# GpSimd's order in a two-layer similarity kernel: the rows' first remainder in front of the addition instead of behind it

**Profiler page.** One profiled execution on the slowest core, in us unless ns is written; L12 is line 12 of the kernel. 1 busy time (PEld: TensorE's weight loads), 2 busy tenths in 40 slices (PEclk: granted clock), 3 DMA queues, 4 the chain that ended last, 5 costly groups with the idle time before them and its releaser, 6 DMA issues.

```text
span 993.3 us, 23465 instructions; the slowest of 8 cores (989.3 to 993.3 us)
## 1 busy us (share of the span) xinstructions
PE 853.0 (86%) x9698; PEld 834.2 (84%) x9698; DVE 783.4 (79%) x1084; ACT 732.4 (74%) x1247; POOL 739.1 (74%) x390
## 2 busy tenths in 40 slices
PE   0000499999999999999999889999999999999997
PEld 0000289999999999999999779999999999999996
DVE  4778868988989988988999966676677777777776
ACT  0000089888888888888886369888888889888874
POOL 0000178788988888898888579688888899888887
PEclk9999999999999999999999899999999999999999
DMA  9999402344444555200000002444444444211224
GB/s 277 331 332 333 150 2 88 111 142 154 150 159 165 176 176 175 89 2 1 2 2 2 1 1 89 176 171 170 165 165 166 175 165 166 86 81 78 89 89 175
DMA packets 9897, 129.80 MB, mean 131 GB/s; under 512 B 1216, under 2 KB 1472, under 8 KB 2240
## 3 DMA queue, kind: packets, MB, share of 16 engines
q1 hardware_dynamic: 9792, 128.31, 35.8%
HBM read 74.24 MB, written 54.07 MB: 129 GB/s over the span
## 4 chain that ended last, share of the span: by engine, by line
PE 83%; DMA 10%; DVE 4%; issue 1%; SPq 1%; ACT 1%; POOL 0%; POOLq 0%; DVEq 0%; ACTq 0%
PE num_ps L686 23%; PE t_ps L613 22%; PE s_ps L649 21%; PE den_ps L669 15%; DMA tile<-x_dram 6%; DMA band_c<-bands_c_dram 4%; DVE stats L723 1%; PE t_ps L566 1%; PE num_ps L559 1%; SPq L300 1%; DVE mid L843 0%; DVE den_ps L799 0%; DVE shared L808 0%; PE den_ps L597 0%; DVE extra_scale L745 0%
## 5 line engine op out<-in xcount | busy, mean ns | idle before, releaser
L379 POOL TENSOR_TENSOR tile<-tile,shared 128x960 f32<-128x960 f32 (+1 forms) x129 | 272.6, 2114 | 111.3 <-DVE shared L821 111.3
L387 POOL TENSOR_TENSOR low<-mid 128x1024 bf16<-128x1024 f32 (+3 forms) x131 | 242.9, 1855 | 13.9 <-DVE mid L843 13.9
L686 PE MATMUL num_ps<-band_c,sT 128*128 128x120 f32 (+1 forms) x2048 | 252.4, 277 | 0.0
L613 PE MATMUL t_ps<-band_w,square 128*128 128x130 f32 (+1 forms) x2048 | 250.8, 275 | 1.7 <-DVE mid L843 1.6
L686 PEld LDWEIGHTS num_ps<-band_c,sT 128*128 128x128 f32 (+1 forms) x2048 | 240.1, 193 | 0.1
L613 PEld LDWEIGHTS t_ps<-band_w,square 128*128 128x128 f32 (+1 forms) x2048 | 237.6, 187 | 2.8 <-DVE mid L843 1.8
L843 DVE SCALAR_TENSOR_TENSOR mid<-t_ps,rvar_col,top 128x1024 f32<-128x1024 f32 (+3 forms) x131 | 164.7, 1259 | 82.6 <-ACT top L460 82.3
L460 ACT ACTIVATE top<-t_ps,rvar_col 128x512 bf16<-128x512 f32 (+1 forms) x256 | 174.7, 687 | 64.6 <-PE t_ps L613 50.3
L723 DVE BATCH_NORM_STATS2 stats<-tile 128x6 f32<-128x384 f32 (+3 forms) x357 | 166.7, 522 | 27.5 <-DMA tile<-x_dram 27.5
L799 DVE SCALAR_TENSOR_TENSOR den_ps<-den_ps,shared 128x960 f32<-128x960 f32 (+1 forms) x129 | 143.0, 1109 | 52.0 <-ACT shared L515 50.8
L509 ACT ACTIVATE shared<-den_ps 128x480 f32<-128x480 f32 (+1 forms) x254 | 131.6, 550 | 55.1 <-DVE den_ps L828 55.1
(11 more groups left out here) (69 smaller groups left out, 966.2 us busy)
## 6 DMA issues: line engine op xcount, KB each, us to landing
tile<-x_dram SPq DMA_DIRECT2D x24, 2112.0 KB, 28.0
out_dram<-tile SPq DMA_DIRECT2D x15, 2112.0 KB, 7.1
first_layer_out<-tile SPq DMA_DIRECT2D x9, 2112.0 KB, 14.5
tile<-first_layer_out SPq DMA_DIRECT2D x9, 2112.0 KB, 8.7
tile<-x_dram SPq DMA_DIRECT2D x2, 1056.0 KB, 39.3
out_dram<-tile SPq DMA_DIRECT2D x3, 528.0 KB, 2.7
out_dram<-tile SPq DMA_DIRECT2D x2, 264.0 KB, 2.1
band_w<-bands_w_dram SPq DMA_DIRECT2D x1, 512.0 KB, 38.9
```

Of the source, the lines that this page charges most:

```text
L379: nc.gpsimd.tensor_tensor(rows[:, segs, 0:n], rows[:, segs, 0:n], ratio[:, segs, :], ALU.subtract).then_inc(rows_out, 1)
L387: nc.gpsimd.tensor_tensor(low[q % 2][0:n, bank], mid[q % 2][0:n, bank], top_half(mid[q % 2][0:n, :])[:, bank], ALU.subtract).then_inc(low_ ...
L613: last = nc.tensor.matmul(t_ps[0:n, into:into + WN], square[visit % 2][:, e * BSEG + (2 * b + r) * HALVES + j, 0:n], band_w[:, 1, j, at:at ...
L686: last = nc.tensor.matmul(num_ps[:, b * BANK + s * m:b * BANK + (s + 1) * m], sT[q % 2][0:n, pixels], band_c[0:n, at:at + m], start=(s == ...
```

**Starting point.**

| | us |
|---|---|
| three timed runs, median (lowest to highest) | 993.0 (992.38 to 995.12) |
| the profiled execution | 995.14 |
| its span, slowest core (all cores) | 993.3 (989.3 to 993.3) |
| TensorE matmul busy in it | 853.0 (86%) |
| VectorE busy | 783.4 (79%) |
| GpSimd busy | 739.1 (74%) |
| ScalarE busy | 732.4 (74%) |

**Computes.**

```python
def conv(x):                        # windows (1, 5, 20) over rows, columns, channels
    s = box_sum(x, 2, 5)            # sum over 5 columns, zero-padded
    num = box_sum(s * s, 3, 20)     # its square, summed over 20 channels
    d = box_sum(box_sum(x * x, 2, 5), 3, 20)
    denum = d * norm                # norm: how many columns each window really has
    return nan_to_num(num / denum, nan=1.0)

def gn(v):                          # 32 groups of 12 channels
    m, s = mean(g, (1, 2, 4)), var(g, (1, 2, 4))
    return (g - m) / sqrt(s + 1e-5)
```

**Patch.** GpSimd makes `cut_rows_mid(q+3)` in front of `add_ratio(q)` in each step that has both. Nothing else differs.

```diff
                         if q + 2 < end and in_thirds(q + 2):
                             cut_rows_low(q + 2)
-                        add_ratio(q)
                         if q + 3 < end and in_thirds(q + 3):
                             cut_rows_mid(q + 3)
+                        add_ratio(q)
```

**Forecast.** The first layer was taken to be bound by a weigh, GpSimd, row sums loop, the second by TensorE. Gains of 11.55 (blocks 11 to 51) and 0.45 (53 to 61) gave 993.0 − 12.0 = 981.0 us, range 978.0 to 985.0.

**Outcome.** Run time went down by 1.4%.

The changed kernel took 979.84 us (median of 4 runs, 978.45 to 980.21) against 994.0 us of the kernel before on the same chip (4 runs): a ratio of 0.986, 95% interval 0.984 to 0.987, that is 12.6 to 15.9 us less. In a later comparison it was 979.79 against 991.36, 0.988 (0.986 to 0.989). 981.0 was forecast. In a few executions one die ran slower; those are left out of all comparisons.

A forecast was written before the change was run, and what follows sets the result against it.

The forecast's parts named there:

- The gap and its releaser: First layer, odd blocks' row sums: TensorE idles 0.55 us a pair until GpSimd's `rows_low` ends; the whole gap goes.
- There is no other gap in it: TensorE's first-layer pair of 13.51 us: idle only 0.55 us, in front of the row sums.
- the one that the prediction names: First-layer loop: weigh, four GpSimd steps, row sums, and round again; said to bound that layer.
- The 21 pairs: First layer, row sums of odd blocks 11 to 51: 21 gaps of 0.55 us close, 11.55 us; a pair 12.96.
- What is late next: Three limits held against a 12.96 us pair: the reciprocal's loop, VectorE, and the end of the first layer.
- The reciprocal's loop: First layer, `den` needs the previous block's `refine`: passes by 0.07 us; no loss counted, bound 0.1 a pair.
- VectorE's pair: First layer before the late joins: at most 6.37 us a block, 12.74 a pair, below 12.96.
- 1.2 us of spare time: `rows_low` of block 27 would end near 307.38, while TensorE would want it at 308.62.
- the tail: End of the first layer, joins from block 52: VectorE limits; blocks 53 to 61 gain 0.45 us, block 63 nothing.
- There the removed wait buys only 0.09 a pair: First layer from block 52: VectorE's 6.71 us block makes 13.42 a pair against 13.51; 5 pairs, 0.45 us.
- Contention: Moved GpSimd step beside VectorE's `weigh`, statistics and `whole_den`: no slowdown, 0 us taken; `weigh` stays 1.16.
- The second layer: Bound by TensorE alone, without a gap: gains and loses nothing, pair unchanged at 12.64 us.

The follow-up runs named there:

- the version with PSUM scales: Changed kernel with the far channels' scales (two VectorE instructions before the first layer) taking one operand from PSUM: 976.59 us, 0.985, beside the changed kernel's 979.79.
- the kernel with the second remainder first: Kernel before, with `cut_rows_low` (second remainder) ahead of `cut_low` (low part) at odd steps: 1087.12 us.

**Why the prediction came out as it did.**

**The gap and its releaser: right, but one gap and one loop were missed.** TensorE waited for `rows_low`, and the wait is gone in the kernel with the first layer's order alone and comes back by parts when parts of the step go back. "There is no other gap in it" was wrong by 0.03 us: `den` of the even block waited for the low part, and the loop through it (13.50) bound the kernel at least as tightly as the one that the prediction names (13.49).

**The 21 pairs: right in mechanism, 6% small.** 12.96 was forecast for a pair and 12.93 measured, so 0.58 each instead of 0.55, 12.25 us instead of 11.55. The block in thirds gave just the 0.55 (6.80 to 6.25); the other 0.03 is the wait for the low part.

**What is late next: right for the pairs.** The reciprocal's loop passed as forecast, closely: in the changed kernel `refine` of block 26 ends at 306.27, and `den` of block 27 starts at 306.43. VectorE's pair stayed under TensorE's. But I left out a loop that also lies close, GpSimd's through the row sums: without the first remainder two pairs of it take 25.1 us, against TensorE's 25.86. I gave the second remainder 1.2 us of spare time from the first pair alone, with the addition unhindered; in the steady state the addition waits again for `weigh` (0.72 us in front of the even one, where I had said nearly nothing), and the spare is 0.77.

**The term that failed: the tail.** "There the removed wait buys only 0.09 a pair", and nothing behind block 61: together 0.45, measured 1.90. Two readings were wrong. I took a block in which the trace brackets no idle time of VectorE as VectorE's own cost; the kernel with the change in the tail alone showed 6.65 instead of 6.71, since VectorE still waited for `den` there, by less than the trace brackets. And I took block 61's 9.22 as fixed, without asking why a product of 11 numbers took 2.27 us.

**Contention: right for the moved step, and not thought to its end.** `weigh` takes 1.16 us in the changed kernel too. The Trainium skill, page "SBUF — State Buffer", section "Who interferes with whom", names beside the exempt instructions those that can take the shared port pair, where their operands meet its conditions: copies, casts and products with a scalar. The traces agree three times over: L738, L737 and L745 end within 0.05 us of the end of GpSimd's instruction, and the cast in the version with PSUM scales within 0.13. I had read the rule for the moved step only, not for what GpSimd's shifted addition would meet.

**The second layer: right.** 12.65 for a pair in every kernel that left the low part's place alone.

**The sum.** 12.0 forecast, 14.4 in the traces: 0.7 from the pairs, 1.5 from the tail, 0.2 from the transition at block 9 (6.84 us before, 6.68 after), which I had left out. That 981.0 lies so near the measured 979.84 is in part chance: from 993.0 the 14.4 would have given 978.6, and the two comparisons of the same kernels gave 14.2 and 11.6 us.

**What to carry to other kernels.**

When an engine waits at the same place every period, follow the releaser back until the row of work reaches an engine's own idle time: a step that does not need what that engine waits for belongs into the wait. Add the loop up over as many periods as it takes to close, and compare it with the next engine's own period; the difference is all the gain there is, and part of the step is enough to get it. A row without bracketed idle time can still hold short waits: compare it with the same row of a kernel in which its feeder comes early. A tiny instruction with a long duration that ends together with another engine's instruction points to a standstill, and changing its form can be worth more than the reordering beside it.

**What the runs showed of the hardware.**

After 2.40 us of waiting, TensorE's `den` matmuls came 0.10 us apart instead of 0.05 for a while (the kernel with the second remainder first, granted clock 0.95 from 200 to 400 us), so a wait put into TensorE's row cost more than its length. Between the layers the same wait of 1.64 us was followed by sixteen matmuls in 2.04 us in one execution of the changed kernel and in 3.68 us in another. VectorE's small products, copies and casts on SBUF alone stood still beside GpSimd's instructions for up to 2.4 us (0.16 to 0.27 without), while the operations with one operand in PSUM that the rows show did not (`weigh` 1.16 us in both neighbourhoods, the scales from PSUM 0.21).
